# A decoder layer on eight cores: 36 warm products at the start instead of 20, and a tail whose residual is added by TensorE

**Trace summary.** The page is one execution under the profiler, slowest core; times in us unless marked ns, Lnnn a source line. Parts: engine busy times, 40 slices in busy tenths (PEclk is TensorE's granted clock), DMA queues, the critical chain, the costliest instruction groups (busy, mean ns, idle before and its releaser), DMA issues. The chain is left out here.

```text
span 116.3 us, 1809 instructions; the slowest of 8 cores (113.2 to 116.3 us)
## 1 busy us (share of the span) xinstructions
PE 103.0 (89%) x527; PEld 73.0 (63%) x527; DVE 91.3 (79%) x164; ACT 90.0 (77%) x285; POOL 56.9 (49%) x64
## 2 busy tenths in 40 slices
PE   6699999989979998989999989999999998797340
PEld 6335556456848665849568848976777877585210
DVE  0002997898998997996999999999999999647441
ACT  4005869996989999999999999979997994768200
POOL 6013600698159329899360409027944345099500
PEclk9999999999999999999999999999999999999755
DMA  3999513182279957999530000000000000000001
GB/s 83 242 288 316 179 32 148 20 262 96 62 136 247 243 201 230 332 386 359 220 123 0 0 0 0 6 0 0 0 3 0 0 0 6 0 3 0 0 0 45
DMA packets 3548, 12.41 MB, mean 107 GB/s; under 512 B 426, under 2 KB 594, under 8 KB 3410
## 3 DMA queue, kind: packets, MB, share of 16 engines
q1 hardware_dynamic: 3538, 12.29, 34.1%
HBM read 12.13 MB, written 0.16 MB: 106 GB/s over the span
## 5 line engine op out<-in xcount | busy, mean ns | idle before, releaser
L985 DVE TENSOR_TENSOR_SCAN st<-dA,dBu 128x1024 f32<-128x1024 f32 x8 | 19.6, 2452 | 0.1
L621 ACT ACTIVATE probs<-PC,nbias,rinv 128x256 f32<-128x256 f32 x32 | 17.6, 563 | 0.3
L1427 PE MATMUL PC<-kT,qT 128*128 128x256 f32 x64 | 15.7, 386 | 1.8 <-DVE kT L938 0.7
L496 POOL TENSOR_SCALAR probs<-probs,rsinv 128x256 f32<-128x256 f32 x24 | 12.0, 517 | 8.6 <-DVE rsinv L1099 8.6
L1427 PEld LDWEIGHTS PC<-kT,qT 128*128 128x128 f32 x64 | 11.6, 190 | 7.1 <-issue 4.5
L506 POOL TENSOR_TENSOR y_acc<-y_acc,prod 128x512 f32<-128x512 f32 x6 | 10.6, 1773 | 10.6 <-DVE prod L996 10.6
L560 ACT ACTIVATE square<-qkv 128x128 bf16<-128x128 f32 x48 | 14.2, 297 | 1.3 <-DVE qkv L902 1.1
L1488 PE MATMUL PA<-wo_sb,attnT 128*128 128x256 f32 x64 | 15.0, 380 | 0.2 <-ACT attnT L706 0.2
L1468 PE MATMUL PD<-pT,qkv 128*128 128x512 f32 x28 | 13.3, 598 | 0.8 <-DVE pT L971 0.8
L636 ACT ACTIVATE dA<-dt,A 128x255 f32<-128x255 f32 x32 | 13.9, 505 | 0.0
L1488 PEld LDWEIGHTS PA<-wo_sb,attnT 128*128 128x128 f32 x64 | 11.8, 190 | 2.4 <-issue 1.0
(11 more groups left out here) (170 smaller groups left out, 226.3 us busy)
## 6 DMA issues: line engine op xcount, KB each, us to landing
w_sb<-in_w_qkvT SPq DMA_DIRECT2D x7, 512.0 KB, 7.2
b_all<-b_scratch SPq DMA_DIRECT2D x4, 512.0 KB, 10.9
wo_sb<-in_w_oT SPq DMA_DIRECT2D x1, 2048.0 KB, 19.3
c_all<-c_scratch SPq DMA_DIRECT2D x4, 256.0 KB, 11.8
w_sb<-in_c_fc SPq DMA_DIRECT2D x2, 512.0 KB, 19.2
w_sb<-in_c_projT SPq DMA_DIRECT2D x2, 512.0 KB, 6.5
xw<-in_x_w_first SPq DMA_DIRECT2D x2, 384.0 KB, 4.5
par<-in_params_ctx SPq DMA_DIRECT2D x1, 322.5 KB, 6.4
```

Of the source, the lines that this page charges most:

```text
L496: last = nc.gpsimd.tensor_scalar(probs[:, s % 2, t, j], probs[:, s % 2, t, j], rsinv[:, s % 2, t * REP + j:t * REP + j + 1], 1.0, ALU.mult ...
L621: last = nc.scalar.activation(probs[:, s % 2, t, j], PC[:, t, j * L:(j + 1) * L], ACT.Exp, bias=nbias[:, s % 2, k:k + 1], scale=rinv[:, s ...
L985: nc.vector.tensor_tensor_scan(st[:, :, :].rearrange("p n l -> p (n l)"), dA[:, k % 2].rearrange("p n l -> p (n l)"), dBu[:, k % 2].rearra ...
L1427: nc.tensor.matmul(PC[:, t, j * L:(j + 1) * L], qT[:, j * L + t * P:j * L + (t + 1) * P], kT[:, :], start=(j == 0), stop=False, skip_group ...
```

**Timings so far.**

- median of 3 runs: 117.68 us (117.56 to 118.26)
- the profiled execution's own time: 118.14 us
- its span on the slowest core (core 6): 116.3 us
- spans of the eight cores: 113.2 to 116.3 us
- busy: PE, DVE, ACT, POOL: 89%, 79%, 77%, 49% of the span
- DMA: idle behind slice 21 of 40 but for single transfers

**Task.**

```python
x = _layernorm(x + attention(x))          # 16 heads, 8 kv heads, float32
x = _layernorm(x + ssm(ctx_1024, gate=x)) # selective scan over 256 steps, gated by silu(x)
x = _layernorm(x + ffn(x))

def ternary_quantize(w):
    scale = max(mean(abs(w)), 1e-5)
    return scale * clip(round(w / scale), -1, 1)

def ffn(x):
    h = square(relu(x @ ternary_quantize(c_fc)))      # 256 -> 1024
    xmax = max(max(h, axis=-1), 1e-5)
    h = round(h / xmax * 255) / 255 * xmax
    return h @ ternary_quantize(c_proj).T             # 1024 -> 256
```

**Patch.** The first run of warm products grows from 20 to 36. LN1's factors are taken for each token tile by itself, with VectorE's order around them changed. The first matrix is rounded in two halves, its clip stands behind the gate, in two halves, and the up projection's first half waits for the first one only. The second matrix's rounding on GpSimd waits for both of these clips and ends with a multiplication by 1 where it had the lower clip; VectorE now clips both sides. The transposed x2 is kept in two banks, and each chunk of it is passed on by itself. In place of VectorE's x2 + factor * product, an identity scaled by the inverse factor, made on VectorE, brings x2 into the down projection's accumulation as its first product; LN3 reads PSUM, and its epsilon is scaled by the square of that factor. Declarations of tiles and semaphores are left out.

```diff
@@ -35,7 +35,7 @@
 
 RING = 4
 
-WARM_UP = (20, 10)
+WARM_UP = (36, 10)
 FILL = (30, 6, 8, 20)
 
 WHOLE = 3
...
@@ -338,6 +338,10 @@
         def probsT(s, c):
 
             return PB[:, 0, :] if s + 1 == STEPS and c == 0 else PD[:, c, :]
+
+        def operand(c):
+
+            return (PB[:, 1, 0:P], PD[:, 0, 0:P])[c]
 
         def input_of(eng, k):
 
@@ -380,7 +384,7 @@
             if value > 0:
                 eng.wait_ge(s, value)
 
-        sources = (PA[:, :, 0:HID], PB[:, 0:1, 0:HID], x3p)
+        sources = (PA[:, :, 0:HID], PB[:, 0:1, 0:HID], PB[:, 1:2, 0:HID])
 
         block = ctx.enter_context(nc.Block())
 
@@ -456,8 +460,9 @@
             def round_second(h):
 
                 pool.wait_ge(w2_scaled, h + 1)
+                pool.wait_ge(ternary_ready, 2)
                 half = slice(h * FC // 2, (h + 1) * FC // 2)
-                nc.gpsimd.tensor_scalar(w2q[:, half], pr_sb[:, half], -ROUND, -1.0, ALU.add, ALU.max)\
+                nc.gpsimd.tensor_scalar(w2q[:, half], pr_sb[:, half], -ROUND, 1.0, ALU.add, ALU.mult)\
                     .then_inc(w2_rounded, 1)
 
             def last_identity():
@@ -651,6 +656,12 @@
                 act.wait_ge(winv_ready, 1)
                 nc.scalar.activation(fc_sb, fc_sb, ACT.Copy, bias=ROUND, scale=winv[:, 0:1]).then_inc(w1_scaled, 1)
 
+            def round_first(h):
+
+                act.wait_ge(w1_scaled, 1)
+                nc.scalar.activation(w1r[:, :, halves[h]], fc_sb[:, :, halves[h]], ACT.Copy, bias=-ROUND)\
+                    .then_inc(w1_rounded, 1)
+
             def scale_second(h):
 
                 act.wait_ge(winv_ready, 2)
@@ -706,18 +717,12 @@
                 nc.scalar.activation(attnT[:, HEADS - REP + j], PD[:, j, 0:L], ACT.Copy)\
                     .then_inc(last_attn, 1)
 
-            def round_first():
-
-                act.wait_ge(w1_scaled, 1)
-                nc.scalar.activation(w1r, fc_sb, ACT.Copy, bias=-ROUND).then_inc(w1_rounded, 1)
-
-            def rstd_of(k, tiles):
-
-                act.wait_ge(mv_ready[k], tiles)
-                nc.scalar.activation(lnv[:, k, 0:tiles], mv[:, k, 0:tiles, 1], ACT.Ln, bias=eps_ln[:, :])\
-                    .then_inc(lnv_ready[k], 1)
-                act.wait_ge(lnv_ready[k], 1)
-                nc.scalar.activation(rstd[:, k, 0:tiles], lnv[:, k, 0:tiles], ACT.Exp, scale=-0.5)\
+            def rstd_of(k, t, eps=eps_ln):
+
+                act.wait_ge(mv_ready[k], t + 1)
+                nc.scalar.activation(lnv[:, k, t:t + 1], mv[:, k, t, 1:2], ACT.Ln, bias=eps[:, :]).then_inc(lnv_ready[k], 1)
+                act.wait_ge(lnv_ready[k], t + 1)
+                nc.scalar.activation(rstd[:, k, t:t + 1], lnv[:, k, t:t + 1], ACT.Exp, scale=-0.5)\
                     .then_inc(rstd_ready[k], 1)
 
             def gate_exps():
@@ -733,10 +738,9 @@
                 act.wait_ge(gate_ln, 1)
                 nc.scalar.activation(gate, gate, ACT.Exp, scale=-1.0).then_inc(gate_ready, 1)
 
-            def first_parts():
-                act.wait_ge(x2T_done, 1)
-                nc.scalar.activation(parts[:, 0], PB[:, 1, 0:HID].rearrange("p (c n) -> p c n", c=HC), ACT.Copy)\
-                    .then_inc(part1_ready, 1)
+            def first_parts(c):
+                act.wait_ge(x2T_done, c + 1)
+                nc.scalar.activation(parts[:, 0, c], operand(c), ACT.Copy).then_inc(part1_ready, 1)
 
             def scale_x2():
                 act.wait_ge(gT_done, 1)
@@ -868,25 +872,29 @@
             take_pT(7, 1)
             take_pT(7, 0)
             scale_first()
-            round_first()
+            round_first(0)
             take_last_attn(0)
             take_last_attn(1)
             sum_magnitudes(1, 0)
             sum_magnitudes(1, 1)
-            rstd_of(0, LT)
+            rstd_of(0, 0)
+            rstd_of(0, 1)
+            round_first(1)
             gate_exps()
             gate_log1p()
             gate_sigmoid()
             scale_second(0)
-            first_parts()
+            first_parts(0)
+            first_parts(1)
             scale_second(1)
-            rstd_of(1, 1)
+            rstd_of(1, 0)
             scale_x2()
             square_half(0)
             square_half(1)
             round_half()
             take_act_T()
-            rstd_of(2, 1)
+            act.wait_ge(last_eps_ready, 1)
+            rstd_of(2, 0, last_eps)
 
         @block.vector
         def _(dve):
@@ -1070,8 +1078,9 @@
                     nc.vector.tensor_scalar(floor_unit[:, :], winv[:, 0:1], winv[:, 0:1], Q_EPS, ALU.mult, ALU.mult)\
                         .then_inc(floor_unit_ready, 1)
                 else:
-                    nc.vector.tensor_scalar(down_c[:, :], wscale[:, 1:2], Q_EPS / LEVELS, None, ALU.mult)\
-                        .then_inc(down_c_ready, 1)
+                    dve.wait_ge(winv_ready, 2)
+                    nc.vector.tensor_scalar(down_inv[:, :], winv[:, 1:2], LEVELS / Q_EPS, None, ALU.mult)\
+                        .then_inc(down_inv_ready, 1)
 
             def input_floor():
 
@@ -1080,15 +1089,16 @@
                 nc.vector.tensor_scalar(floor[:, :], mv[:, 1, 0, 1:2], LN_EPS, floor_unit[:, 0:1], ALU.add, ALU.mult)\
                     .then_inc(floor_ready, 1)
 
-            def clip_first():
-
-                dve.wait_ge(w1_rounded, 1)
-                nc.vector.tensor_scalar(w1q, w1r, -1.0, 1.0, ALU.max, ALU.min).then_inc(ternary_ready, 1)
+            def clip_first(h):
+
+                dve.wait_ge(w1_rounded, h + 1)
+                nc.vector.tensor_scalar(w1q[:, :, halves[h]], w1r[:, :, halves[h]], -1.0, 1.0, ALU.max, ALU.min)\
+                    .then_inc(ternary_ready, 1)
 
             def clip_second():
 
                 dve.wait_ge(w2_rounded, 2)
-                nc.vector.tensor_scalar(w2q, w2q, 1.0, None, ALU.min).then_inc(ternary_ready, 1)
+                nc.vector.tensor_scalar(w2q, w2q, -1.0, 1.0, ALU.max, ALU.min).then_inc(ternary_ready, 1)
 
             def take_first_qT():
                 dve.wait_ge(qTr_done, 2)
@@ -1114,13 +1124,13 @@
                 if k == 0:
                     dve.wait_ge(wo_done, t + 1)
                 else:
-                    dve.wait_ge((gT_done, xp_ready)[k - 1], 1)
+                    dve.wait_ge((gT_done, down_done)[k - 1], 1)
                 nc.vector.bn_stats(stats[:, k, t], sources[k][:, t]).then_inc(stats_ready[k], 1)
                 dve.wait_ge(stats_ready[k], t + 1)
                 nc.vector.bn_aggr(mv[:, k, t], stats[:, k, t]).then_inc(mv_ready[k], 1)
 
             def apply(k, t, dst, columns):
-                dve.wait_ge(rstd_ready[k], 1)
+                dve.wait_ge(rstd_ready[k], t + 1)
                 nc.vector.tensor_scalar(dst[:, t, columns], sources[k][:, t, columns], mv[:, k, t, 0:1],
                                         rstd[:, k, t:t + 1], ALU.subtract, ALU.mult).then_inc(xn_ready[k], 1)
 
@@ -1140,10 +1150,10 @@
                 dve.wait_ge(gate_ready, 1)
                 nc.vector.tensor_tensor(gated[:, :, :], xy, gate, ALU.mult).then_inc(gated_ready, 1)
 
-            def second_parts():
-                dve.wait_ge(part1_ready, 1)
-                nc.vector.tensor_tensor(parts[:, 1], PB[:, 1, 0:HID].rearrange("p (c n) -> p c n", c=HC),
-                                        parts[:, 0].bitcast(f32), ALU.subtract).then_inc(part2_ready, 1)
+            def second_parts(c):
+                dve.wait_ge(part1_ready, c + 1)
+                nc.vector.tensor_tensor(parts[:, 1, c], operand(c), parts[:, 0, c].bitcast(f32), ALU.subtract)\
+                    .then_inc(part2_ready, 1)
 
             def relu_half(h):
                 dve.wait_ge(up_done, h + 1)
@@ -1174,27 +1184,29 @@
                 nc.vector.tensor_scalar(act_sq[:, halves[0]], act_sq[:, halves[0]], xinv[:, 0:1], ROUND + COUNT_BITS,
                                         ALU.mult, ALU.add).then_inc(rounded[0], 1)
 
-            def output_scale():
-
-                nc.vector.reciprocal(floor_inv[:, :], floor[:, :]).then_inc(floor_inv_ready, 1)
-                dve.wait_ge(floor_inv_ready, 1)
-                dve.wait_ge(xmax_ready, 1)
-                dve.wait_ge(down_c_ready, 1)
-                nc.vector.tensor_scalar(o_mul[:, :], xmax[:, :], floor_inv[:, 0:1], down_c[:, 0:1], ALU.mult, ALU.mult)\
-                    .then_inc(mul_ready, 1)
+            def input_factor():
+
+                dve.wait_ge(xinv_ready, 1)
+                dve.wait_ge(floor_ready, 1)
+                dve.wait_ge(down_inv_ready, 1)
+                nc.vector.tensor_scalar(x2_factor[:, :], xinv[:, :], floor[:, 0:1], down_inv[:, 0:1], ALU.mult,
+                                        ALU.mult).then_inc(x2_factor_ready, 1)
+
+            def scaled_identity():
+                dve.wait_ge(x2_factor_ready, 1)
+                dve.wait_ge(const_ready, 1)
+                nc.vector.tensor_scalar(x2_scale[:, :], ident[:, :], x2_factor[:, 0:1], None, ALU.mult)\
+                    .then_inc(x2_scale_ready, 1)
+
```

(71 more changed lines are left out.)

**Predicted.** The prediction took two stretches, the start and the tail, to lie on the path that sets the end: 117.68 - 1.6 (start) - 3.1 (tail) = 113.0 us, range 111.6 to 115.6.

**After the run.** The edit cost 5.1% of the run time.

The changed kernel takes 123.67 us (median of four executions, 123.46 to 124.17) where the kernel before takes 117.66 us in the same comparison: a ratio of 1.051, 95% interval 1.046 to 1.055. It is slower by 6 us.

A forecast was written before the change was run, and what follows sets the result against it.

The forecast's parts named there:

- the earlier rise to 2.4 GHz at the start: Start: 16 more warm products close TensorE's idle gap, clock rises some 3 us earlier, first group ends near 9.2; 1.6 us.
- The prediction's way to a slower time: Slow GpSimd form, clock rising no sooner, first group delayed 0.8 us, roundings a microsecond later: 118.9 us; slower given 0.02.
- The tail: Roundings to down projection: earlier release 1.8 us, shorter down projection and x3p step 0.8, LN1 and gate 0.5; 3.1 us.
- the terms of the forecast: Tail: down projection released about 1.8 us earlier, its 1.89 us shrinking by some 0.8, x3p step (0.48 us) gone.
- a comparison of forms: GpSimd, 1,024 elements: add and max 3,632 ns, two multiplications 1,617 ns; add with multiply supposed to run at the faster rate.
- a tail that gains nothing: If addition or bf16 output makes GpSimd slow, roundings still take 7.24 us, end near 110.1; total about 116.2 us.

The follow-up runs named there:

- the tail alone: The changed kernel with its first run of warm products back at 20, all else kept: 113.98 us against 117.35 us, ratio 0.969.

**Why the prediction was wrong.**

It forecast 113.0 us (range 111.6 to 115.6, 0.92 for faster); the changed kernel takes 123.67 us against 117.66 us.

**The cause of the measured outcome.** The 16 added warm products bring on a lower granted clock of TensorE, 0.81, from the first 5 to 12 us to the end. With them the changed kernel takes 123.67 us and has cores at 0.83 or below, as a mean, in all four executions; with 20 in their place and everything else kept it takes 113.98 us and has none. The kernel before with nothing but 36 products has it in five of six executions, at 122.4 to 126.6 us. Within one execution of the changed kernel the four cores at 1.00 take 109.0 to 110.1 us and the four at 0.83 take 121.0 to 121.7 us, so the low clock costs a core about 12 us. It costs so much because TensorE, 89% busy before, had little slack: at 0.81 it is busy from 12 to 100 us without a break and becomes the limit, while VectorE and ScalarE wait.

**The step that failed.** The prediction counted the earlier rise to 2.4 GHz at the start as pure gain (1.6 us). Its sum had no term for what warm products that run on into the first group, on all eight cores, do to the clock afterwards: it took the granted clock of 1.00 in the kernel before as something that stays. The runs showed a clock of 0.81 in its place, 12 us on each core that has it. The prediction's way to a slower time was another one, a slow GpSimd form together with a clock that rises no sooner, and neither happened. Its price of 118.9 us isn't the sum of its terms either: 0.8 and 1.0 us on top of 117.68 give 119.5, or 119.0 with the addition of x2 gone.

**The size of the start.** The local reading was right: the first group took 4.32 us instead of 6.58 on the slowest core of each kernel and ended at 9.1 us, where 9.2 was forecast. What it is worth in the end rests on single executions without a low clock. The kernel before with 36 products took 116.52 us once, against 117.35 us: 0.8 us, half of the 1.6 booked. The changed kernel with 28 products took 112.39 us once, against 113.98 us with 20: 1.6 us. The size stays open between the two.

**The tail.** Forecast 3.1 us; measured 3.4 us with the tail alone (113.98 against 117.35). From the first gated product to the last layer norm's statistics the slowest core needs 7.83 us instead of 11.01, which is 3.2 us of it, and the terms of the forecast are there: the down projection starts 1.7 us sooner behind the gated product (forecast 1.8), takes 1.04 us instead of 1.89 (forecast 0.8 less), and the addition of x2 on VectorE (0.48 us) is gone. The first of these came from a comparison of forms: GpSimd's add with max takes 3.6 us for 1,024 elements, add with multiply 1.04 us, faster than the 1.6 us that was assumed. The prediction gave the slow form a price of its own, a tail that gains nothing. That holds behind the gate: with max put back that stretch takes 10.9 to 11.2 us again, and the whole 116.63 us. The 0.7 us that this kernel still is below 117.35 then lie ahead of the gated product, by two executions.

**What of the trigger is shown, and what is not.** Shown: the number of products alone isn't it. The same 36, with the wait for x put between the first 20 and the last 16, leave the clock alone (114.47 us, ratio 0.974), and 20 products started at 2.8 us, so that they run into the first group without a gap, bring it on in six of six executions (123.3 to 123.9 us). With 28 products, which leave TensorE idle for 0 to 0.9 us ahead of the first group, 4 of 16 pairs of cores have it, with 36 products 14 of 16. Not shown: what the chip measures, and whether the idle gap counts or the later start of the first group that came with it. Pairs of cores with a gap of 0.2 to 0.5 us on one or both cores were throttled, and with the old tail and 36 products 18 of 24 pairs kept their clock, without a gap ahead of the first group on any core traced. Why the changed kernel is hit so much more often (14 of 16 pairs) stays open, as the rest of its change acts long after the fall. The fall came at 4 to 12 us in some executions and at 35 us in another, and once in 20 executions the kernel before had it as well.

In the Trainium skill, "TensorE: Matmul & The Clock Gate", Part 1 (The HAM clock gate), there is a peak-current limiter that takes a die's cores to 13/16 of the clock once three of them run dense products, and holds it while the load lasts. The traces agree with the level (13/16 is 0.8125, the column reads 0.81) and with the holding. They differ on the rest: here the unit is two neighbouring cores, not four, and in 19 of 20 executions of the kernel before, with TensorE 89% busy on every core, no core shows the low clock (in 16 of them by the clocks, in three by the time alone). That the low clock here is this limiter is an inference from the level.

**What to carry to other kernels.**

When a change makes TensorE busier at the same moment on all cores, ask what the granted clock will do, and list a fall to 0.81 among the ways to lose: a kernel at 90% TensorE pays about a tenth of its time, and one pair of cores is enough for the launch. Run such a change several times and look at every core's clock before anything else; a gain of a microsecond from warm-up isn't worth a low clock in most executions, and in the kernels that waited for x with TensorE idle, 0.5 us or more on most cores, the clock was kept here in all but one execution. Split a change of two parts before judging it: this tail alone gained 3.1% and was hidden by the start.

**What the runs showed of the hardware that was not expected.**

- The granted clock of TensorE has a third value in these traces, 0.81, beside 1.00 and 0.50. It comes to pairs of cores, and in every trace here it lasts to the end of the execution.
- GpSimd's tensor_scalar from float32 to bf16, 128x1024: 3.62 us as add and max, 1.04 us as add and multiply.
- VectorE's clip of the first matrix took 2.30 us beside GpSimd's additions in the kernel before, and 1.29 us in two halves where it stands now; GpSimd's addition of two states, which followed inside that stretch, went from 1.59 to 0.72 us. Kernel before:

```profile
94.73 2.30 DVE L1086 TENSOR_SCALAR w_high<-softplus 128x2048 fp32r<-128x2048 bf16 x1
96.02 1.59 POOL L356 TENSOR_TENSOR y_acc<-y_acc 128x256 f32<-128x256 f32 x1
```

and the changed kernel with 20 warm products, core 4:

```profile
97.74 0.72 POOL L360 TENSOR_TENSOR y_acc<-y_acc 128x256 f32<-128x256 f32 x1
101.63 1.29 DVE L1095 TENSOR_SCALAR w_high<-softplus 128x1024 fp32r<-128x1024 bf16 x2
```

By the Trainium skill, "SBUF — State Buffer", section "Who interferes with whom", a tensor_scalar of VectorE in a 2-port mode and a GpSimd instruction block each other, the later one for as long as the earlier one runs. Both durations agree with that, though no run here isolates it or shows in which mode the clip ran.
